# A graph attention kernel: the place of the first half of a batch's segment sums in TensorE's program

### What does this kernel compute?

```python
q = qkv[:, :DH].reshape(n, H, D)            # H = 16 heads, D = 8
k = qkv[:, DH:2 * DH].reshape(n, H, D)
v = qkv[:, 2 * DH:].reshape(n, H, 16)
qe = q[s] * SCALE + (edge_attr @ Wq_rpe + bq_rpe)      # s: the node that receives
ke = k[t] + (edge_attr @ Wk_rpe + bk_rpe)              # t: the node that sends
compat = einsum('ehd,ehd->eh', qe, ke)
attn = segment_softmax(compat, s)
out = segment_sum(v[t] * attn[..., None], s)
```

### What was edited?

The first half of the segment sums of a batch leaves its place between the two groups of transpositions. Both halves now stand together, behind the keys and ahead of the queries. All waits, sizes and operands stay.

```diff
                     for k in range(BATCH):
                         last = nc.tensor.transpose(P_nodes[:, k * 128:(k + 1) * 128], onehot[:, pg, bb * BATCH + k].bitcast(BF16)[:, 1::2], ident_b[:])
                     last.then_inc(node_transposed, 1)
-                sums(range(0, 1))
                 if b == 1 and exists(m, NSC):
...
                     last.then_inc(k_ready, 1)
-                sums(range(1, 2))
+                sums(range(0, 2))
                 if isinstance(n, int) and n == 0 and b == 2:
```

### What did one profiled run look like?

The page is one execution under the profiler, slowest core; times in us unless marked ns, Lnnn a source line. Parts: engine busy times, 40 slices in busy tenths (PEclk is TensorE's granted clock), DMA queues, the critical chain, the costliest instruction groups (busy, mean ns, idle before and its releaser), DMA issues. The chain is left out here.

```text
span 1420.0 us, 31047 instructions
## 1 busy us (share of the span) xinstructions
PE 1198.3 (84%) x8087; PEld 957.3 (67%) x8087; DVE 1069.5 (75%) x3295; ACT 659.3 (46%) x1692; POOL 808.8 (57%) x851
## 2 busy tenths in 40 slices
PE   5687887787788787279999999999999998699996
PEld 5576665666566665157777777777777776477775
DVE  9676676667667666337888888888888888875998
ACT  0222232223222222258777777777777772333331
POOL 0077777777777777577777777777777740000000
PEclk9856655656565555569999999999999998799998
DMA  9310110111011011578777777777777792301002
GB/s 215 103 36 29 35 35 28 35 35 34 29 35 34 29 34 36 136 212 222 210 215 219 203 214 215 196 224 215 205 209 218 200 145 78 80 1 47 1 0 91
DMA packets 149185, 161.19 MB, mean 114 GB/s; under 512 B 77494, under 2 KB 126214, under 8 KB 148886
## 3 DMA queue, kind: packets, MB, share of 16 engines
q0 software_dynamic: 40704, 98.60, 25.7%
q1 hardware_dynamic: 104542, 57.69, 14.9%
q10 hardware_dynamic: 3896, 4.37, 1.1%
HBM read 117.02 MB, written 23.43 MB: 99 GB/s over the span
## 5 line engine op out<-in xcount | busy, mean ns | idle before, releaser
L882 POOL DMA_INDIRECT kv_ring<-kv_rows,rec x440 | 421.3, 957 | 156.7 <-issue 133.0
L446 POOL DMA_INDIRECT edge_records<-record,slot x392 | 384.0, 980 | 140.0 <-issue 134.6
L1157 PE MATMUL ps_z<-weighted,onehot 128*128 128x272 f32 x880 | 248.4, 406 | 28.4 <-DVE acc L1083 28.3
L1157 PEld LDWEIGHTS ps_z<-weighted,onehot 128*128 128x128 f32 x880 | 160.3, 193 | 57.7 <-DVE acc L1083 22.3
L638 PEld LDWEIGHTS ps_a<-running,low_rows 128*128 128x128 f32 x784 | 142.3, 276 | 33.3 <-issue 33.3
L638 PE MATMUL ps_a<-running,low_rows 128*128 128x25 f32 x784 | 140.6, 337 | 9.8 <-issue 9.7
L930 ACT ACTIVATE distance<-iota_row,rec 128x128 f32<-128x128 f32 x440 | 139.2, 390 | 0.4 <-DMA rec<-edge_records 0.4
L1090 DVE TENSOR_TENSOR weighted<-kv_ring,ps_weights 128x1024 f32<-128x1024 f32 x110 | 133.3, 1212 | 5.0 <-ACT weights L936 5.0
L1216 PE MATMUL ps_qk<-kv_ring,ident 128*128 128x256 f32 x440 | 117.9, 391 | 3.4 <-DMA kv_ring<-kv_rows,rec 3.4
L628 PE MATMUL ps_a<-ident_bf,low_b 128*128 128x128 bf16 x392 | 94.1, 290 | 30.5 <-DVE same_before L551 30.5
L1083 DVE TENSOR_TENSOR acc<-acc,ps_z 128x272 f32 x220 | 94.4, 429 | 33.1 <-PE ps_z L1157 21.3
(11 more groups left out here) (221 smaller groups left out, 2331.1 us busy)
## 6 DMA issues: line engine op xcount, KB each, us to landing
q_pair<-q_sb SPq DMA_DIRECT2D x220, 96.0 KB
rec<-edge_records SPq DMA_DIRECT2D x28, 480.0 KB, 6.0
kv_ring<-kv_rows,rec POOLq DMA_INDIRECT x440
edge_records<-record,slot POOLq DMA_INDIRECT x392, 2.2
kv_rows<-kv_out SPq DMA_DIRECT2D x25, 192.0 KB
x_sb<-in_x_dram ACTq DMA_DIRECT2D x1, 3072.0 KB
attr_sb<-in_edge_attr_dram SPq DMA_DIRECT2D x1, 2646.0 KB
out_dram<-kv_ring SPq DMA_DIRECT2D x4, 640.0 KB
```

The source lines that it names most:

```text
L446: nc.gpsimd.indirect_dma_start(out=records, out_offset=bass.IndirectOffsetOnAxis(ap=slot[:, u, k:k + 1], axis=0), in_=record[:, u, k, :], ...
L882: nc.gpsimd.indirect_dma_start(out=kv[:, u, t, :], out_offset=None, in_=kv_rows, in_offset=bass.IndirectOffsetOnAxis(ap=rec[:, u, t, DST:D ...
L1157: last = nc.tensor.matmul(bank(pz, bz, k), onehot[:, pz, bz * BATCH + 2 * k + t], weighted[:, bz % 2, 2 * k + t].rearrange("p h d -> p (h ...
```

### How long did it take before?

| | before |
|---|---|
| device time, median of 3 | 1417.13 us (1416.05 to 1422.75) |
| the profiled execution's own time | 1421.73 us |
| its span in the profile | 1420.0 us |
| TensorE matmuls busy | 1198.3 us (84%) |
| VectorE busy | 1069.5 us (75%) |
| ScalarE busy | 659.3 us (46%) |
| GpSimd busy | 808.8 us (57%) |
| TensorE busy, 570 to 1090 us (inside the loop) | 466.43 of 520 us, granted clock 0.94 |
| granted TensorE clock, whole span | 0.822 |

### Faster or slower?

New time over old: 1.0424, so slower.

| | before | after |
|---|---|---|
| device time, median | 1417.38 us (4 runs) | 1478.62 us (1474.85 to 1486.66, 4 runs) |
| ratio | | 1.0424, 95% interval 1.039 to 1.0459 |
| span of the profiled execution | 1420.0 us | 1473.3 us |
| TensorE matmuls busy | 1198.3 us (84%) | 1196.1 us (81%) |
| granted clock, 600 to 1100 us | 0.97 | 0.98 |

The kernel is slower by 1478.62 - 1417.38 = 61 us. TensorE has the same work per batch and nearly the same clock in these 500 us (0.97 and 0.98; from 640 to 1180 us it is 1.00 in both), and is busy for 44 us less of them.

A forecast was written before the change was run, and what follows sets the result against it. TensorE was taken to pace the attention loop at 21.02 us per chunk. 3 x 0.85 - 0.4 = 2.15 us per chunk made 59 us over 27.5 chunks, taken as 57: 1474 us, range 1445 to 1498.

The forecast's parts named there:

- That TensorE sets the pace where the change acts: Attention loop: TensorE takes 21.02 us per chunk of four batches; GpSimd's gathers come close behind, about 5.0 us against 5.25.
- That the hole stays and its filling is paid for elsewhere: Between node and attribute transpositions TensorE still waits for ScalarE's node-row copy; the sums' 1.00 us is added behind the key matmuls.
- That the first sums hide nothing at the keys: Behind the key matmuls the moved first sums hide the keys' copy, but the second sums hide it already.
- 0.85 us more in three batches of four: Attention loop, three batches of a chunk: the hole stays and the sums come on top, 0.85 us more in each.
- 0.4 us less in the remaining batch: Fourth batch counted: the 0.89 us wait for VectorE's addition goes and weight transpositions fill part of the hole, 0.4 us less.
- The clock: TensorE's clock may be granted lower once it has holes; this widened the range upwards, with no size of its own.
- The rival that a place side by side delays the queries: Behind the keys, two sums side by side hold the queries back by 1 us and VectorE passes it on; no chance given.

### Why was the prediction right, and where it missed?

**Main cause, shown.** The change made the kernel 61 us slower (1417.38 to 1478.62 us, ratio 1.0424, 1.039 to 1.0459) because the first sums used to run while TensorE would have waited anyway, and are now paid for in full. A chunk of four batches, in the same place of the loop, is 2.49 us longer. In its first and fourth batches in order of time, 0.81 and 0.90 us of that, the wait is for ScalarE's copy: the node and attribute transpositions write the same PSUM bank, the copy stands between them, and TensorE takes its matmuls in order. In the changed kernel the attribute transpositions wait 48.5 us for that copy within 500 us of the loop. They had waited 4.3, nearly all of it in the first batches, which run no sums.

In the second and third batches, 0.78 us together, the wait is for VectorE: it works almost without a stop (0.23 us idle) from the carries of the second batch to the product of the third (816.41 to 823.50 us), and TensorE's attribute matmuls can't start before that product has ended. The third batch's first sums used to run ahead of these matmuls and now come behind them. With the sums moved in the third batch alone, the second and third took the same 11.65 us as with the whole change.

A filler of 1.0 us in the old place, in three of four batches, left the mean chunk at 23.43 us, and the kernel took 1483.90 us, 5 us more and within the spread of the changed kernel's runs (1474.85 to 1486.66), for some 80 us of work: the place is free. The sums are not free where they stand now.

**That TensorE sets the pace where the change acts: right for two batches of four.** A chunk of four batches grew from 21.02 to 23.51 us. In the second and third batches of the changed kernel VectorE's stretch of work sets it, as said above. The gathers, close behind before, fell back (their idle time rose from 156.7 to 209.8 us).

**That the hole stays and its filling is paid for elsewhere: right.** The copy still ends about 1.2 us after the node transpositions start, and the attribute transpositions start 1.24 us after them with nothing in between. The Trainium skill, "TensorE: Matmul & The Clock Gate", part 2, section "Step-by-step: what each phase is for", says that only weight loads are pulled ahead while the matmuls keep the order of the program. The trace agrees: no matmul of the sums moved into the 0.84 us, though in the kernel before the same sums ran in that place without a wait. The Trainium skill's "Perfetto Trace Analysis", section "Optimization Strategy", reads the same gap, repeated on the engine that should be saturated, as a possible sign that there isn't enough SBUF or PSUM for the next tile. The trace fits that: the gap of 0.83 to 0.98 us comes back in two of four batches and is the wait for one shared bank.

**That the first sums hide nothing at the keys: right.** TensorE's wait for the keys' copy was 4.7 us in those 500 us before and after, all of it in the first batches, which run no sums. From 645 us on there is none in either kernel: the second half of the sums had hidden it already.

**0.85 us more in three batches of four: right in two, by luck in the other.** They cost 0.81, 0.74 and 0.90 us. In the two that cost 0.81 and 0.90 the hole is the node copy's, 0.84 to 0.98 us, as predicted. In the batch that cost 0.74, the second of the chunk, TensorE now waits 0.41 us for VectorE's little scans of the carries and 0.17 us for its product, which the prediction did not have. These waits cost nothing of their own: with this batch left as before and the sums moved in the next one alone, the two together took 11.65 us, the same as with both moved.

**0.4 us less in the remaining batch, the third of the chunk in order of time: wrong.** The prediction took the 0.89 us wait of the sums for an addition to be a cost that goes when the sums come later. In the changed kernel that batch is 0.04 us longer, not 0.4 shorter, and only because the batch ahead of it grew by 0.74. With the move made in that batch alone the kernel took 1436.76 us, 18 us more than before (1418.90 in runs made together with it): the batch grew by 0.78 us. VectorE, late from its scans, also ends the product that frees the key and query banks late, and TensorE met that wait next (0.87 us). The prediction looked at the first wait in the row and not at what the same late engine releases a step later. For the second and third batches together the prediction had 0.85 - 0.4 = 0.45 us, and they cost 0.78. It stayed small in the total, in part by luck, as two errors have opposite signs. The prediction summed 2.15 us per chunk, and the mean over 18 chunks grew by 2.45. It counted 27.5 chunks, but the sums run beside the transpositions in 25.5 only. So its 59 us (it took 57, without a working for the last 2) stand beside 25.5 x 2.45 = 62, and the kernel lost 61.

**The clock: no loss.** The range was widened upwards for a lower granted clock. From 640 to 1180 us it was 1.00 in both kernels, with holes of up to 1 us in each batch of the changed one and TensorE's busy share between 600 and 1100 us down from 94% to 85%. The 0.97 and 0.98 of 600 to 1100 us come from the first eight batches, which run no sums and are the same program in both kernels (see the last section).

**The rival that a place side by side delays the queries is refuted.** With the first sums put ahead of the attribute matmuls, so that the queries follow the keys as closely as in the kernel before but the hole stays open, the kernel took 1478.29 us, the same as the changed kernel, where the rival asked for 1417. With one of the two tiles of the first sums back in the hole it took 1453.51 us, which alone would fit the rival (1456 us) better than the hole (1440): the three batches concerned won 0.46, 0.46 and 0.45 us, and the third of the chunk, left as it was, gave 0.46 us back, as VectorE's stretch holds the second and third at 11.65 us together.

**What stays open.** What the move would cost in the second batch alone, or with the third left as it was, no run shows. To take the hole away itself, the two groups of transpositions would need a bank each, and all eight are in use: the rows, the maxima and the weights one each, keys and queries two, the sums three. Two halves of one bank were not tried. The Trainium skill, "PSUM — Partial Sum Buffer", section "PSUM bank collisions raise a hardware error", asks for engines to be kept apart by bank and quadrant, whatever the addresses. No run here shows that.

### What carries over to other kernels?

Before independent work is moved on an in-order engine, look at what the neighbours of its old place wait for: work between a write to a PSUM bank and the next write to it was nearly free here while another engine copied the bank out, and cost 0.8 to 0.9 us for its 1.0 us elsewhere. Such a filler may cover several waits (here the node copy, the carries and the product), and none of them shows in the steady trace while it is in place. Where two batches are tied by another engine's stretch of work, add them up before a gain or a loss is given to one of them. A wait for a late engine is not gained by moving what waits: ask what that engine releases next, since the following instruction may meet the same delay.

### What was not expected of the hardware?

Eight matmuls of the sums in a row took 1.83 us, two groups of four took 1.01 and 0.94 us, about 0.1 us per batch for splitting the run. Behind the attribute transpositions the sums started after 0.33 us, where the attribute matmuls had started after 0.24. Behind the node transpositions they start after 0.23, so the change from bf16 to fp32 does not account for it, and the cause is open. With these two, covering the waits for the product brought nothing (1478.29 against 1478.62 us).

Holes of 0.3 to 1 us, one or two in each batch of 5 to 6 us, left the granted clock where it was, 1.00 from 640 to 1180 us in both kernels.

The first eight batches of the loop run no sums and are the same program in all six kernels. They took 55.22 us in the profiled execution before (granted clock 0.60 from 589 to 640 us) and 50.66 after (0.74). In the other four they took 50.76 and 51.11 us at 0.75 and 0.74, and 57.13 and 56.07 us at 0.58 and 0.59. The last of these is the kernel with the filler. Some 5 us between two single executions can come from there and say nothing of a change. In the steady loop, chunks of one kind agreed within 0.1 us in each kernel.
